# Separate counters for scales and rounding, separate load signals, a new instruction order, and added products of zeros on TensorE

### What does this kernel compute?

```python
x = x + tanh(g_xattn[0]) * autocorrelation(layernorm(x), ctx, ctx)      # "mix"
x = x + tanh(g_ffn[0])   * experts(layernorm(x), A, B, router, keys)    # "moe"
x = x + tanh(g_xattn[1]) * attention(layernorm(x), ctx, Wq, Wk, Wv, Wo) # "attn"
x = x + tanh(g_ffn[1])   * ffn(layernorm(x), W0, b0, W1, b1)            # "ffn"

def quant_dequant(x):              # per row and chunk of 128, e4m3
    scale = maximum(max(abs(chunk)), 0.0001) / 448
    return float8_e4m3(chunk / scale) * scale

def ffn(X, W0, b0, W1, b1):        # 512 -> 1792 -> 512
    D = gelu(quant_dequant(bf16(X)) @ quant_dequant(W0).T + b0)
    return bf16(quant_dequant(bf16(D)) @ quant_dequant(W1).T + b1)
```

### What was edited?

Tokens and context get a semaphore each. The counters of the scales (`ffn_scale`, 4 a group) and of the rounding (`ffn_dq`, now 4 a group) are apart, and the lists of all engines are written in another order. `warm` puts products of a tile of zeros into an unused bank: 9 at the start of TensorE's list and 36 in 15 places of the second tile's last stage, each with a semaphore that it waits for. The arithmetic on the data is the same.

```diff
 # statistics, spectra_k
-                dve.wait_ge(x_loaded[t], 32)
+                dve.wait_ge(x_loaded[t], 16)
-                pe.wait_ge(x_loaded[t], 32)
+                pe.wait_ge(ctx_loaded[t], 16)
 # gelu, diagonal_d, scaled; hidden counts on ffn_scale, rounded on ffn_dq (DQ = 4)
-                    act.wait_ge(ffn_dq, ((t - 1) * NG + g) * DQ + 1)
+                    act.wait_ge(ffn_scale, ((t - 1) * NG + g) * DQ + 1)
-                act.wait_ge(ffn_dq, n * DQ + 4)
+                act.wait_ge(ffn_scale, n * DQ + 4)
-                act.wait_ge(ffn_dq, n * DQ + 3)
+                act.wait_ge(ffn_scale, n * DQ + 3)
...
+        def warm(pe, stage, count, free, products):
+
+            pe.wait_ge(stage, count)
+            for _ in range(products):
+                pe.matmul(bank[free][:, :].rearrange("p (k c) -> p k c", c=P), zeros,
+                          zeros.unsqueeze(1).broadcast_to([P, 4, P]), start=True, stop=True)
...
 # SyncE
             load.raw(sp, 0)
+            load.first_tables(sp)
             load.raw(sp, 1)
             load.tokens(sp, 0)
-            load.first_tables(sp)
+            load.mixed(sp, 0)
             load.tokens(sp, 1)
...
 # TensorE
+            warm(pe, zeros_ready, 1, 3, 9)
             mix_pe.spectra_k(pe, 0)
             mix_pe.spectrum_q(pe, 0)
+            mix_pe.wide(pe, 0, 0)
             mix_pe.correlate(pe, 0)
...
             attn_pe.attend(pe, 1, 0)
+            prep.turn(pe, 13)
             attn_pe.output(pe, 1, 0)
+            attn_pe.output(pe, 1, 1)
             ffn_pe.turn_x(pe, 0)
-            attn_pe.output(pe, 1, 1)
             attn_pe.output(pe, 1, 2)
-            prep.turn(pe, 13)
...
             ffn_pe.down(pe, 0, 3)
+            warm(pe, updated["attn"], T, 4, 2)
+            warm(pe, invstd["ffn"], 2 * T, 4, 2)
+            warm(pe, ffn_xq, XQ + 3, 4, 3)
+            warm(pe, ffn_xq, XQ + 6, 4, 4)
             ffn_pe.turn_x(pe, 1)
+            warm(pe, ffn_xq, 2 * XQ, 4, 2)
             ffn_pe.up(pe, 1, 0)
             ffn_pe.up(pe, 1, 1)
             ffn_pe.up(pe, 1, 2)
             ffn_pe.up(pe, 1, 3)
+            warm(pe, ffn_gelu, NG + 1, 4, 2)
+            warm(pe, ffn_scale, NG * DQ + 3, 4, 3)
+            warm(pe, ffn_scaled, NG + 1, 4, 4)
             ffn_pe.turn_d(pe, 1, 0)
+            warm(pe, ffn_dq, (NG + 1) * DQ, 4, 2)
             ffn_pe.down(pe, 1, 0)
+            warm(pe, ffn_dq, (NG + 1) * DQ + 1, 4, 3)
             ffn_pe.turn_d(pe, 1, 1)
+            warm(pe, ffn_dq, (NG + 2) * DQ, 4, 2)
             ffn_pe.down(pe, 1, 1)
+            warm(pe, ffn_dq, (NG + 2) * DQ + 1, 4, 3)
             ffn_pe.turn_d(pe, 1, 2)
+            warm(pe, ffn_dq, (NG + 3) * DQ, 4, 1)
+            warm(pe, ffn_dq, (NG + 3) * DQ + 1, 4, 2)
+            ffn_pe.turn_d(pe, 1, 3)
+            warm(pe, ffn_dq, (NG + 4) * DQ, 4, 1)
             ffn_pe.down(pe, 1, 2)
-            ffn_pe.turn_d(pe, 1, 3)
             ffn_pe.down(pe, 1, 3)
 # ScalarE, second tile
+            ffn_act.result(act, 0)
             ffn_act.gelu(act, 1, 0)
             ffn_act.gelu(act, 1, 1)
             ffn_act.scaled(act, 1, 0)
-            ffn_act.result(act, 0)
...
 # VectorE, last stage
             attn_dve.update(dve, 1)
             statistics(dve, "ffn", 1)
-            ffn_dve.rounded(dve, 0, 2)
-            ffn_dve.hidden(dve, 0, 3)
+            ffn_dve.rounded(dve, 0, 3)
             ffn_dve.scales_x(dve, 1)
-            ffn_dve.rounded(dve, 0, 3)
             ffn_dve.rounded_x(dve, 1)
             ffn_dve.hidden(dve, 1, 0)
+            ffn_dve.hidden(dve, 1, 1)
             ffn_dve.rounded(dve, 1, 0)
-            ffn_dve.hidden(dve, 1, 1)
+            ffn_dve.hidden(dve, 1, 2)
             ffn_dve.rounded(dve, 1, 1)
-            ffn_dve.hidden(dve, 1, 2)
+            ffn_dve.hidden(dve, 1, 3)
             ffn_dve.rounded(dve, 1, 2)
-            ffn_dve.hidden(dve, 1, 3)
+            ffn_dve.rounded(dve, 1, 3)
             ffn_dve.update(dve, 0)
-            ffn_dve.rounded(dve, 1, 3)
             ffn_dve.update(dve, 1)
```

More of the change, by code:

```diff
@@ L123, in build @@
         ident_bf = take("ident_bf", [P, P], BF16)[:, :]
+        zeros = take("zeros", [P, P], BF16)[:, :]
         take = carve(SLAB, WEIGHTS)
@@ L192, in build @@
         x_loaded = [sem(f"x_loaded{t}") for t in range(T)]
+        ctx_loaded = [sem(f"ctx_loaded{t}") for t in range(T)]
         low_loaded, wo_loaded, bias_loaded = sem("low_loaded"), sem("wo_loaded"), sem("bias_loaded")
@@ L1243, in _ @@
             load.raw(sp, 0)
+            load.first_tables(sp)
             load.raw(sp, 1)
             load.tokens(sp, 0)
-            load.first_tables(sp)
+            load.mixed(sp, 0)
             load.tokens(sp, 1)
+            load.other_tables(sp)
+            load.store_largest(sp, 0)
             load.raw(sp, 2)
-            load.store_largest(sp, 0)
-            load.other_tables(sp)
+            load.mixed(sp, 1)
+            load.store_largest(sp, 1)
             load.gate_values(sp)
-            load.store_largest(sp, 1)
+            load.raw(sp, 3)
@@ L1253, in _ @@
+            load.context(sp, 0)
+            load.router_keys(sp)
+            load.spread_largest(sp, 0)
+            load.store_largest(sp, 2)
+            load.raw(sp, 4)
             load.w_kv(sp)
-            load.context(sp, 0)
-            load.store_largest(sp, 2)
-            load.spread_largest(sp, 0)
             load.spread_largest(sp, 1)
-            load.router_keys(sp)
-            load.raw(sp, 3)
             load.experts_a(sp)
             load.experts_b(sp)
-            load.raw(sp, 4)
+            load.raw(sp, 5)
@@ L1263, in _ @@
             load.spread_largest(sp, 2)
             load.store_largest(sp, 3)
+            load.context(sp, 1)
             load.spread_largest(sp, 3)
-            load.raw(sp, 5)
-            load.context(sp, 1)
+            load.store_largest(sp, 4)
             load.w_q(sp)
-            load.store_largest(sp, 4)
             load.raw(sp, 6)
+            load.store_largest(sp, 5)
             load.raw(sp, 7)
+            load.raw(sp, 8)
+            load.store_largest(sp, 6)
+            load.spread_largest(sp, 6)
@@ L1272, in _ @@
             load.spread_largest(sp, 4)
-            load.store_largest(sp, 5)
-            load.store_largest(sp, 7)
[L1275 to L1280, removed]
+            load.store_largest(sp, 8)
+            load.raw(sp, 9)
+            load.spread_largest(sp, 8)
+            load.biases(sp)
+            load.spread_largest(sp, 5)
+            load.raw(sp, 11)
@@ L1281, in _ @@
+            load.raw(sp, 10)
+            load.store_largest(sp, 9)
+            load.store_largest(sp, 7)
+            load.spread_largest(sp, 9)
             load.spread_largest(sp, 7)
-            load.spread_largest(sp, 6)
-            load.raw(sp, 11)
             load.w_o(sp)
-            load.store_largest(sp, 8)
-            load.spread_largest(sp, 8)
             load.raw(sp, 12)
-            load.store_largest(sp, 9)
+            load.raw(sp, 13)
             load.store_largest(sp, 10)
-            load.raw(sp, 13)
+            load.store_largest(sp, 11)
@@ L1302, in constants @@
         def constants(pool):
+            pool.memset(zeros, 0.0).then_inc(zeros_ready, 1)
             pool.memset(u_largest[:, :, :], 0.0).then_inc(blocks_clear, 1)
@@ L1390, in _ @@
             prep.turn(pe, 5)
-            attn_pe.of_rows(pe, 1, 0)
+            attn_pe.turn_x(pe, 1)
+            attn_pe.of_rows(pe, 0, 1)
+            prep.turn(pe, 6)
             attn_pe.turn_p(pe, 0, 0)
             attn_pe.turn_p(pe, 0, 1)
+            attn_pe.of_rows(pe, 1, 0)
+            prep.turn(pe, 7)
+            attn_pe.turn_p(pe, 0, 2)
             attn_pe.of_rows(pe, 1, 1)
-            prep.turn(pe, 6)
-            attn_pe.turn_p(pe, 0, 2)
+            prep.turn(pe, 8)
             attn_pe.queries(pe, 1, 0)
-            prep.turn(pe, 7)
-            attn_pe.queries(pe, 1, 1)
-            prep.turn(pe, 8)
             attn_pe.turn_p(pe, 0, 3)
@@ L1403, in _ @@
             attn_pe.attend(pe, 0, 2)
+            prep.turn(pe, 9)
+            attn_pe.queries(pe, 1, 1)
+            attn_pe.attend(pe, 0, 3)
             attn_pe.queries(pe, 1, 2)
-            prep.turn(pe, 9)
-            attn_pe.attend(pe, 0, 3)
+            prep.turn(pe, 10)
+            attn_pe.attend(pe, 0, 0)
             attn_pe.score(pe, 1, 0)
-            attn_pe.attend(pe, 0, 0)
             attn_pe.score(pe, 1, 1)
@@ L1418, in _ @@
             attn_pe.output(pe, 0, 5)
-            prep.turn(pe, 11)
+            attn_pe.turn_p(pe, 1, 0)
             attn_pe.output(pe, 0, 6)
+            prep.turn(pe, 12)
             attn_pe.output(pe, 0, 7)
@@ L1522, in _ @@
             prep.scaled(act, 7, 0)
+            prep.scaled(act, 7, 1)
             attn_act.queries(act, 0, 0)
+            prep.scaled(act, 8, 0)
+            prep.scaled(act, 8, 1)
             attn_act.queries(act, 0, 1)
-            prep.scaled(act, 7, 1)
```

(118 more changed lines are left out.)

118 lines of the change are left out of this document (57 added, 61 removed).

### Where does the old version spend its time?

How to read it: one execution, slowest core, us unless ns; L and a number is a source line. 1 busy time by engine, 2 the same in 40 slices (tenths; PEclk the granted TensorE clock), 3 DMA queues, 4 the chain that set the end, 5 groups by cost and what they waited for, 6 DMA issues and landing times.

```text
span 208.4 us, 2936 instructions; the slowest of 8 cores (205.0 to 208.4 us)
## 1 busy us (share of the span) xinstructions
PE 172.0 (83%) x886; PEld 113.4 (54%) x886; DVE 152.8 (73%) x353; ACT 122.1 (59%) x378; POOL 37.4 (18%) x38
## 2 busy tenths in 40 slices
PE   0259955979989999999999999997799975884762
PEld 0118432634336878977989986465445454443450
DVE  2775798988958987768999996998627689147561
ACT  2921565064072195778969999958535756167541
POOL 1160004014051405404044404042400010000000
PEclk9999995999999999999999999999579996588555
DMA  6957989001897201875864633700000000000011
GB/s 124 279 141 260 214 240 337 26 0 39 273 308 291 102 1 37 200 221 129 305 227 153 140 117 62 244 2 2 0 0 0 3 0 0 0 0 0 2 50 50
DMA packets 12691, 23.85 MB, mean 114 GB/s; under 512 B 2306, under 2 KB 2563, under 8 KB 12676
## 3 DMA queue, kind: packets, MB, share of 16 engines
q1 hardware_dynamic: 12676, 23.67, 38.4%
HBM read 23.08 MB, written 0.58 MB: 114 GB/s over the span
## 4 chain that ended last, share of the span: by engine, by line
PE 59%; ACT 16%; DVE 14%; issue 5%; DMA 3%; POOL 1%; SPq 1%; ACTq 0%; DVEq 0%; POOLq 0%
PE bank L781 12%; PE bank L723 5%; PE bank L737 5%; PE bank L731 4%; PE bank L992 4%; PE bank L556 4%; ACT u_scaled L281 4%; PE bank L576 3%; DMA ctx_sb<-in_ctx 3%; PE bank L1017 3%; PE bank L403 2%; PE bank L373 2%; PE bank L770 2%; PE bank L384 2%; ACT a_o L866 2%
## 5 line engine op out<-in xcount | busy, mean ns | idle before, releaser
L310 POOL TENSOR_TENSOR u_power<-u_scaled,u_power 128x1024 bf16<-128x1024 f32 x14 | 29.9, 2133 | 90.1 <-DVE u_scaled L304 90.1
L281 ACT ACTIVATE u_scaled<-u_raw,prep_small 128x128 f32<-128x128 bf16 x112 | 34.8, 393 | 7.5 <-DVE prep_small L272 4.9
L781 PE MATMUL bank<-wo,a_o 128*128 128x512 f32 x48 | 24.9, 662 | 3.2 <-ACT a_o L866 3.2
L723 PE MATMUL bank<-a_nT,wqkv 128*128 128x128 f32 x192 | 22.5, 276 | 0.0
L723 PEld LDWEIGHTS bank<-a_nT,wqkv 128*128 128x128 f32 x192 | 22.0, 192 | 0.1
L330 DVE SCALAR_TENSOR_TENSOR w<-w,bank 128x1024 fp32r<-128x1024 f32 x14 | 17.0, 1212 | 5.4 <-PE bank L322 5.4
L266 DVE TENSOR_REDUCE u_largest<-u_raw 128x8 f32<-128x1024 bf16 x14 | 16.8, 1202 | 4.8 <-DMA u_raw<-in_W 4.8
L1017 PE MATMUL bank<-w,f_dT 128*128 128x512 f32 x28 | 12.8, 599 | 6.0 <-ACT f_dT L1034 6.0
L304 DVE TENSOR_TENSOR u_scaled<-u_scaled,u_power 128x1024 f32<-128x1024 f32 x14 | 17.0, 1217 | 0.1
L781 PEld LDWEIGHTS bank<-wo,a_o 128*128 128x128 f32 x48 | 9.3, 207 | 12.5 <-issue 8.7
L1075 ACT ACTIVATE f_scaled<-f_act,small 128x128 f32<-128x128 bf16 x28 | 9.0, 391 | 9.1 <-DVE small L1136 9.1
(11 more groups left out here) (148 smaller groups left out, 339.7 us busy)
## 6 DMA issues: line engine op xcount, KB each, us to landing
w<-unit_largest SPq DMA_DIRECT2D x14, 512.0 KB, 6.1
u_raw<-in_W SPq DMA_DIRECT2D x14, 256.0 KB, 5.0
wqkv<-in_Wqkv SPq DMA_DIRECT2D x1, 3072.0 KB, 15.9
wo<-in_Wo SPq DMA_DIRECT2D x1, 3072.0 KB, 13.9
wqkv<-in_Wqkv SPq DMA_DIRECT2D x1, 1536.0 KB, 9.2
low_a<-in_A SPq DMA_DIRECT2D x1, 1024.0 KB, 12.2
low_b<-in_B SPq DMA_DIRECT2D x1, 1024.0 KB, 14.4
unit_largest<-u_row SPq DMA_DIRECT2D x56, 1.0 KB
```

The lines of the kernel that those rows point to most:

```text
L281: last = act.activation(u_scaled[:, u % SCALED, c, :], u_raw[:, r, c, :], ACT.Copy, scale=u_inv[:, r, c:c + 1])
L310: pool.tensor_tensor(power, u_scaled[:, u % SCALED, :, :], power, ALU.subtract).then_inc(prep_q, 1)
L723: last = pe.matmul(bank[m][:, g * P:(g + 1) * P], wqkv[:, c, block], a_nT[:, t, c, :], start=(c == 0), stop=(c == KD - 1))
L781: last = pe.matmul(bank[4][:, :], a_o[:, k, :, :], wo[:, k, :], start=(k == 0), stop=(k == WO_CHUNKS - 1))
```

### How fast was the old version?

| what | value |
|---|---|
| time, median of 3 runs | 210.31 us (209.41 to 210.4) |
| time of the profiled execution | 210.18 us |
| its span on the slowest core (core 7) | 208.4 us |
| spans of the 8 cores | 205.0 to 208.4 us |
| PE busy / VectorE busy / ScalarE busy / GpSimd busy | 172.0 / 152.8 / 122.1 / 37.4 us |
| chain that ended last, by engine | PE 59%, ACT 16%, DVE 14%, issue 5%, DMA 3% |
| mean granted TensorE clock, core 7 | 0.901 |
| DMA | 23.85 MB, mean 114 GB/s |

### What was predicted before the run?

Bounds: loads and half-rate matmuls at the start, TensorE from about 36 to 145 us, a ring of waiting engines at low clock last. Sum: 4.5 + 1 + 3 + 1.3 + 1.2 - 0.7 = 10.3 us, so 200.0 us (194.5 to 205.5).

### Did it help?

Run time went down by 4.7%.

The changed kernel takes 200.39 us (median of 4 runs, 199.74 to 203.08) against 210.25 us before: a ratio of 0.9528 with a 95% interval of 0.9489 to 0.9567, or 9.9 us less. Some executions of a kernel show a lower granted clock on the cores of one die and take longer; the ratios leave them out, while medians and ranges contain them (203.08 us here, 208.71 us in experiment 2 and 220.48 us in experiment 4; without them the median is 200.28 us here and 204.75 us in experiment 2). The profiled execution took 199.74 us, with a span of 197.0 us on its slowest core (core 0); the spans of the eight cores are 193.6 to 197.0 us.

What follows compares the result with a forecast made beforehand.

Steps and rivals of the forecast that it cites:

- The ring in the last stage: Last stage, engines waiting for one another: ScalarE's scaling and two handoffs leave the path between groups, about 4.5 us gained.
- The clock in the last stage: Last stage: products of zeros fill TensorE's gaps, so matmul steps on the path run at full clock, 3 us gained.
- The first tile's rounding moved away: Last stage: the first tile's rounding, moved into the wait for the second tile's norm, gives another 1 us.
- a gain of 1.8 us: Start and middle together: 1.3 us from the statistics, 1.2 us from a faster clock, less 0.7 us for the middle.
- The statistics freed from the context: Start: the statistics wait for the context, which they don't read; without that wait, 1.3 us gained.
- A faster clock at the start: Start: nine products of zeros, ending well before the context lands, bring a faster clock for the first matmuls, 1.2 us gained.
- The new order of the middle: Full middle stretch: the new order can hardly win, as TensorE has 2% idle there; 0.7 us taken off.
- The feared way to a slower kernel: Middle: an earlier transposition of prepared weights holds TensorE's list, costing 13 us, for 213 us; chance of a slower kernel 7%.

Runs made afterwards that it cites:

- experiment 2: The changed kernel with the second tile's last stage in the order of the kernel before, products of zeros kept: 205.64 us, ratio 0.9769 to the kernel before.
- experiment 4: The changed kernel without the nine products of zeros at the start of TensorE's list: 199.36 us, ratio 0.9451 to the kernel before.

### Why the prediction came out right, and which of its steps did not

The prediction was 200.0 us (194.5 to 205.5), the measured time 200.39 us. The main cause of the measured outcome is the last stage: with the last stage's part of the change alone (and a signal each for tokens and context) the kernel took 197.71 us against 209.96 us, 12.3 us less. By the traces 11.1 to 11.4 us of that lie behind the second tile's attention update, on each of the eight cores. The rest of the change, alone, made it 1.3 us slower (210.58 us, ratio 1.0063, 1.0037 to 1.0089). For the last stage the sum had 8.5 us (4.5 for the ring, 3 for the clock, 1 for a rounding moved away), and for start and middle a gain of 1.8 us. The two errors, 3.8 us too little and about 3 us too much, nearly cancel: that the total came within 0.4 us is luck.

**The ring in the last stage: predicted 4.5 us, measured 4.4 to 5.2 us. Right in mechanism and size.** Before, each group's rounding on VectorE waited for ScalarE's scaling of that group, and the next group's largest values waited for the rounding. With the old order put back for the second tile the kernel took 205.64 us, against 200.39; with no products of zeros in either, 208.15 against 203.76. The reading that carried it was the distance from a group's largest values to its rounding, 3.10 us with 1.2 us of VectorE's own work in it. Once the next group's largest values come ahead of the rounding, the roundings start 3.2 and 3.0 us apart in place of 4.6 and 5.2 us. The 3.10 us was one group's; the group ahead had 2.44 us, so that reading overstates what the two give, and the gain of a clock that stays up with shorter gaps, which the prediction did not count here, is in the measured number. The split counters are what permits that order. The Trainium skill, in "Trainium Architecture — The Big Picture" (Inside one NeuronCore), says that each engine has its own instruction stream and that they meet only at semaphores; here the trace agrees, in that ScalarE waited 1.16 us for the second group's scales with the old order put back, and has no such wait in the new order.

**The clock in the last stage: predicted 3 us, measured 3.4 us. Right.** Without the 36 products of zeros there, the kernel took 203.76 us against 200.39 us and the granted clock was 0.58 and 0.64 in two stretches from 175 us on; with them it is 1.00 to the end, and four products take 1.20 us in place of 2.08. The Trainium skill, "TensorE: Matmul & The Clock Gate" (Part 1: The HAM clock gate), has it that "the default state is throttled, and activity releases the throttle"; the trace agrees, since the zeros do nothing but keep the engine active, and the level is 2.4 GHz with them (1.00) and 1.2 GHz for most of the time without (0.58 and 0.64).

**The first tile's rounding moved away: predicted 1 us, measured 2.8 us. Too small.** I counted one rounding that now runs in the wait for the second tile's norm. The stretch from the second tile's attention update to its quantised x went from 9.75 to 6.92 us. In the kernel before, VectorE spent 169.03 to 172.0 us of it on the first tile's third rounding and the fourth group's scales; both now run ahead of the attention update, while TensorE is still at the output products. The 6.92 us stayed the same, on every core, with the second tile's old order and no zeros. Two kernels that differ only in the order of the first tile's last stage took 208.15 and 210.58 us, 2.4 us apart (3.6 us by their ratios to the kernel before, 0.9890 and 1.0063).

**The statistics freed from the context: predicted 1.3 us, measured nothing.** They begin at 8.70 us in place of 8.50 on the slowest cores, and at 8.3 us in place of 7.8 us in the mean over all. The semaphore no longer holds them, but VectorE's list still has the second weight unit's largest values ahead of them, and the new order of loads brings that unit at 6.95 us, while VectorE began on it at 5.38 us before. I read what ended the wait and not what would end it next. With the same signal and the loads in the order of before, they begin at 7.1 us: the signal gave 0.7 us at that point, and the new order of loads took it back.

**A faster clock at the start: predicted 1.2 us, measured nothing.** The first block of 16 products does run in 2.00 us in place of 3.67. But without the nine zeros it takes 2.12 us on the slowest core, and the kernel 199.36 us, so the zeros are not what it needs; four real matmuls that the new order puts ahead of the block are the likely cause, which no run takes out alone. And TensorE is then idle for 3.36 us, so that the second block takes 3.67 us in place of 2.00.

**The new order of the middle: predicted a loss of 0.7 us.** With start and middle together the sum had a gain of 1.8 us; alone they cost 1.3 us. The mean core is not slower (206.7 against 206.6 us), but the slowest is, by 1.2 us, and the slowest sets the time. One step of the spread is the clock: after an idle time of 2.2 us of TensorE at about 147 us it fell on some cores and not on others, and the stretch between the two tiles' attention updates then takes 1.7 us longer on the former (25.9 against 24.2 us), the slowest core among them. The sum had no term for cores that differ. Why the same idle time ends at either level is open. The half-rate block of the start, 3.67 us on some cores and 2.14 on others where it had been 2.00 on all, does not explain it: in the changed kernel the core that finished first had 3.67 us, as the slowest had.

**What stays open.** The halves give -12.3 and +1.3 us, which makes 11.0 us; the full change gave 9.9 us (9.1 to 10.7 by its interval). Part of it is that in three of its four executions its time lay 2.2 to 2.7 us above the span of its slowest core, and that of the other kernels 1.7 to 2.0 us, for which no run shows a reason.

**The feared way to a slower kernel**, TensorE held up by 13 us in the full middle, did not come: busy 43.80 of 45 us from 54 to 99 us, against 44.10, and 26.83 of 28 us from 99 to 127, against 27.72.

### What carries over to other kernels?

When one engine does two steps of each group and another engine works between them, write the first step of the next group ahead of the second step of this one; a counter shared by both steps is often what forbids it. Before counting on a wait that is taken away, look at what stands ahead of the instruction in its own engine's list, and at which load it will wait for then. Test the parts of a combined change apart: here one half gave 12.3 us and the other took back 1.3 us, and the whole was slower than its better half.

### What did the runs show of the hardware that was not expected?

- The same products of zeros held the clock on all of the last stage with short gaps (1.00), and with the longer gaps of the old order on two cores of the eight but not on the others of the same execution (0.73 and 0.72 in two stretches of 6 us on one of them).
- After an idle time of 2.2 us that all eight cores of the changed kernel share at about 147 us, the clock fell on four and stayed at 1.00 on four. It makes 26.3 or 24.7 us of the same stretch of work.
- A block of 16 equal products took 2.00 us on all eight cores of the kernel before at about 24 us, and 2.14 to 3.67 us by core in the changed kernel at about 23 us, after an idle time of 3.35 to 3.37 us on every core. Cores that run the same program fall into different clock levels there.
- The row of the granted clock does not show the start: the 16 products at 15.56 us of the kernel before took 3.67 us in a stretch where that row gives 1.00.
